# Row 0's total ahead of the exponential, one column block turned a slot later, the last chunk's chain recut, and no relu pass in the first stage

### What is the reference?

```python
h = maximum(layernorm(x), 0)                     # x: 4096 x 128, float32
x = x + hyperbolic_gnn(h, adj, embed, layer, embed_bias, layer_bias)
h = maximum(layernorm(x), 0)
x = x + agnn(h, adj, beta1, beta2)

# hyperbolic_gnn: norms, arctanh and tanh of row norms around two products
#   h = h_add(exp_map(log_map(h) @ embed), embed_bias)
#   neigh = exp_map(adj @ log_map(h))
#   h_add(exp_map(log_map(concat(x, neigh)) @ layer), layer_bias)
# agnn, twice, each followed by leaky(0.3):
#   xn = h / norm(h);  s = beta * (xn @ xn.T)
#   softmax(where(adj > 0, s, -1e9)) @ h
```

### Which lines change?

In the first stage the relu pass is dropped: the transposes read the normalised rows, and the relu is taken by the copy out of PSUM. The products with `web` follow each block of products with `embed`, and `web` itself is computed earlier on VectorE. The adjacency loads wait until all of x is in. In the last chunk, ScalarE runs slot 1 (its second exponential) ahead of the first Tanh, and VectorE runs slot 1 ahead of the product and the split; the chain of small operations that ran unbroken before slot 10 is cut in two around it, the copy to `x_sb` moves behind the squares, and the last block of rows is made between slots 11 and 12 and turned at 12, not 11. Row 5's columns are turned at its last half plus 11, not plus 10. In slots that end row 0, `first_total` runs ahead of the exponential, and `first_flush` behind it. The column copy alternates between two tiles by layer.

```diff
@@ -291,8 +288,8 @@
         LAYER = NH // 2
         NP = NC * (NC - 1) // 2
         row_ending = {r.last: i for i, r in enumerate(rows_of)}
-        LAST_CHUNK_AT = 11
-        turned_at = {LAST_CHUNK_AT: (0, NC - 1), **{rows_of[a].last + 10: (1, a) for a in range(NC)}}
+        LAST_CHUNK_AT = 12
+        turned_at = {LAST_CHUNK_AT: (0, NC - 1), **{rows_of[a].last + (11 if a == 5 else 10): (1, a) for a in range(NC)}}
         columns_before = {n: sum(m < n for m in turned_at) for n in turned_at}
         SUMS_AT = 2 * NC - 1
         SUMS_AT_OF = {4: (0, 1), 5: (2,), 6: (3,), 7: (4,), 8: (5,), 14: (6,), SUMS_AT: (7,)}
...
@@ -317,6 +317,8 @@
         def _(sp):
             for i in range(XP):
                 sp.dma_start(x_sb[:, ts(i, NB // XP), :], x_v[:, ts(i, NB // XP), :]).then_inc(x_in[i], 16)
+
+            sp.wait_ge(x_in[XP - 1], 16)
             def load(k, c):
                 sp.dma_start(ring[:, k, :, :], adj_tiles[k, c, :, :, :]).then_inc(tile_in[k], 16)
...
@@ -405,10 +407,10 @@
             def h_transposes(r):
-                pe.wait_ge(h_ready, r + 1)
+                pe.wait_ge(xs_ready, r + 1)
                 wait(pe, ht_copied, r - 1)
                 for b in range(CB):
-                    last = nc.tensor.transpose(ht_ps[r % 2][:, ts(b, P)], h_sb[:, r * CB + b, :], ident[:, :])
+                    last = nc.tensor.transpose(ht_ps[r % 2][:, ts(b, P)], scr_b[:, r * CB + b, :], ident[:, :])
                 last.then_inc(ht_done, 1)
             h_transposes(0)
...
@@ -421,11 +423,12 @@
                     last = nc.tensor.matmul(g_ps[r % 2][:, b, :], ht_sb[:, ts(r * CB + b, P)], w1[:, 0:F],
                                             start=True, stop=True)
                 last.then_inc(g_done, 1)
-
-            pe.wait_ge(web_made, 1)
-            for b in range(NB):
-                last = nc.tensor.matmul(gb_ps[:, b:b + 1], ht_sb[:, ts(b, P)], web[:, :], start=True, stop=True)
-            last.then_inc(gb_done, 1)
+                if r == 0:
+                    pe.wait_ge(web_made, 1)
+                for b in blocks(r):
+                    last = nc.tensor.matmul(gb_ps[:, b:b + 1], ht_sb[:, ts(b, P)], web[:, :], start=True, stop=True)
+                last.then_inc(gb_done, 1)
+
             pe.wait_ge(weights_in, 16 * 5)
             pe.wait_ge(g_copied, NC)
             for r in range(NC):
...
@@ -771,12 +770,9 @@
                     act.wait_ge(g_copied, NC)
                 nc.scalar.activation(h1_sb[:, ts(r, CB), :], h1_ps[r % 4], ACT.Copy).then_inc(h1_copied, 1)
-            relu(0)
             for r in range(NC):
-                if r + 1 < NC:
-                    relu(r + 1)
                 act.wait_ge(ht_done, r + 1)
-                nc.scalar.activation(ht_sb[:, ds(r * CH, CH)], ht_ps[r % 2], ACT.Copy).then_inc(ht_copied, 1)
+                nc.scalar.activation(ht_sb[:, ds(r * CH, CH)], ht_ps[r % 2], ACT.Relu).then_inc(ht_copied, 1)
                 if r:
                     g_out(r - 1)
             g_out(NC - 1)
...
@@ -811,6 +807,41 @@
                 on(ACT.Tanh, sm(5, CB), sm(4, CB))
                 on(ACT.Copy, x_sb[:, ds(c * CB, CB), :], t1[:, :, :])
+            def asked_for():
+                asks[1] += 1
+                act.wait_ge(asked, asks[0] + asks[1])
+
+            def chunk_squares():
+                asked_for()
+                for b in range(CB):
+                    last = nc.scalar.activation(t3[:, b, :], t1[:, b, :], ACT.Square,
+                                                accum_out=small[:, 2, CB + b:CB + b + 1])
+                last.then_inc(told, 1)
+
+            def chunk_relu(c):
+                asked_for()
+                for b in range(CB):
+                    last = nc.scalar.activation(t2[:, b, :], t1[:, b, :], ACT.Relu, bias=small[:, 3, b:b + 1])
+                last.then_inc(chunk_made, 1)
+                act.wait_ge(chunk_made, 1)
+                for b in range(CB):
+                    last = nc.scalar.activation(t3[:, b, :], t2[:, b, :], ACT.Square,
+                                                accum_out=small[:, 2, CB + b:CB + b + 1])
+                last.then_inc(told, 1)
+                nc.scalar.activation(x_sb[:, ds(c * CB, CB), :], t1[:, :, :], ACT.Copy)
+
+            def chunk_rows(c):
+                asked_for()
+                for b in range(CB):
+                    last = nc.scalar.activation(t2[:, b, :], t2[:, b, :], ACT.Copy, scale=small[:, 1, b:b + 1])
+                last.then_inc(chunk_made, 1)
+                act.wait_ge(chunk_made, 2)
+                for b in range(CB):
+                    last = nc.scalar.activation(t3[:, b, :], t2[:, b, :], ACT.Copy, scale=small[:, 9, b:b + 1])
+                last.then_inc(xn_ready[0], 1)
+                nc.scalar.activation(src[0][:, ds(c * CB, CB), F:2 * F], t2[:, :, :], ACT.Copy, scale=FS)\
+                    .then_inc(told, 1)
+
             def turn(c, parity, first):
                 asks[0], asks[1] = c * ASKS_CHUNK + start, 0
                 gnn_chunk(c, parity, first)
...
@@ -820,26 +851,16 @@
                 c = NC - 1
                 asks[0], asks[1] = c * ASKS_CHUNK + start, 0
-                rows = ds(c * CB, CB)
-
-                def asked_for():
-                    asks[1] += 1
-                    act.wait_ge(asked, asks[0] + asks[1])
-
                 act.wait_ge(agg_tiles, c * NT + NT)
                 act.wait_ge(w_done, c)
                 nc.scalar.activation(at_sq, acc_ps[:, 1, :], ACT.Square)
                 nc.scalar.activation(at_sb, acc_ps[:, 1, :], ACT.Copy).then_inc(at_ready, 1)
                 pause(-1)
+                pause(0)
                 on(ACT.Tanh, sm(5, CB), sm(4, CB))
                 split_columns(0, c - 1, xt_before_ps)
-                pause(0)
                 pause(1)
-                asked_for()
-                for b in range(CB):
-                    last = nc.scalar.activation(t3[:, b, :], t1[:, b, :], ACT.Square,
-                                                accum_out=small[:, 2, CB + b:CB + b + 1])
-                last.then_inc(told, 1)
+                chunk_squares()
                 for i in (2, 3, 4):
                     pause(i)
                 log_terms(sm(4, CB), sm(5, CB), sm(6, CB))
...
@@ -847,27 +868,11 @@
                 on(ACT.Tanh, sm(5, CB), sm(4, CB))
                 for i in (6, 7, 8):
                     pause(i)
-                on(ACT.Copy, x_sb[:, rows, :], t1[:, :, :])
-                asked_for()
-                for b in range(CB):
-                    nc.scalar.activation(t2[:, b, :], t1[:, b, :], ACT.Relu,
-                                         bias=small[:, 3, b:b + 1]).then_inc(chunk_rows, 1)
-                for b in range(CB):
-                    act.wait_ge(chunk_rows, b + 1)
-                    last = nc.scalar.activation(t3[:, b, :], t2[:, b, :], ACT.Square,
-                                                accum_out=small[:, 2, CB + b:CB + b + 1])
-                last.then_inc(told, 1)
+                chunk_relu(c)
                 pause(9)
-                asked_for()
-                for b in range(CB):
-                    last = nc.scalar.activation(t2[:, b, :], t2[:, b, :], ACT.Copy, scale=small[:, 1, b:b + 1])
-                last.then_inc(chunk_rows, 1)
-                act.wait_ge(chunk_rows, CB + 1)
-                nc.scalar.activation(src[0][:, rows, F:2 * F], t2[:, :, :], ACT.Copy, scale=FS).then_inc(told, 1)
-                for b in range(CB):
-                    last = nc.scalar.activation(t3[:, b, :], t2[:, b, :], ACT.Copy, scale=small[:, 9, b:b + 1])
-                last.then_inc(xn_ready[0], 1)
                 pause(10)
+                chunk_rows(c)
+                pause(11)
             turn(0, 0, True)
             turn(1, 1, False)
...
@@ -1024,14 +1029,12 @@
                 act.wait_ge(xt_done[la], c + 1)
                 if la:
                     wait(act, xt_lo[1], c)
-                else:
-                    act.wait_ge(chunk_low, 1)
-                nc.scalar.activation(columns, columns_ps, ACT.Copy).then_inc(columns_out, 1)
+                nc.scalar.activation(columns[la], columns_ps, ACT.Copy).then_inc(columns_out, 1)
             def columns_high(n):
                 la, c = turned_at[n]
                 act.wait_ge(columns_out, columns_before[n] + 1)
-                nc.scalar.activation(xt[la][:, 0, ds(c * CH, CH)], columns, ACT.Copy).then_inc(xt_hi[la], 1)
+                nc.scalar.activation(xt[la][:, 0, ds(c * CH, CH)], columns[la], ACT.Copy).then_inc(xt_hi[la], 1)
             def slot(n):
                 if n % LAYER == SUMS_AT + 1:
...
@@ -1045,14 +1048,16 @@
                 if n - 1 in turned_at:
                     columns_leave(n - 1)
                     columns_high(n - 1)
-                x = at(n - 4)
-                if x and x.off is not None and x.h == 1 and x.a == 0:
+                i, x = row_ending.get(n - 4), at(n - 4)
```

(183 more changed lines are left out.)

2 lines of the change are left out of this document (removed).

### What did one profiled run look like?

The page is one execution under the profiler, slowest core; times in us unless marked ns, Lnnn a source line. Parts: engine busy times, 40 slices in busy tenths (PEclk is TensorE's granted clock), DMA queues, the critical chain, the costliest instruction groups (busy, mean ns, idle before and its releaser), DMA issues.

```text
span 992.1 us, 22921 instructions
## 1 busy us (share of the span) xinstructions
PE 935.3 (94%) x9024; PEld 698.0 (70%) x9024; DVE 819.4 (83%) x2110; ACT 511.4 (52%) x708; POOL 8.0 (1%) x21
## 2 busy tenths in 40 slices
PE   2789999999997989999999999989999999999996
PEld 1754444444444878788888888768878888888885
DVE  7791888888888987788988898988768788888887
ACT  2720211211216575765656677777565565656564
POOL 0000000000000000000000000000000000000000
PEclk9879999999998999999999999999999999999999
DMA  8219888888881444555555655535655556555630
GB/s 343 94 62 312 278 284 277 278 286 298 275 275 43 168 174 177 207 210 219 211 200 195 244 206 192 183 145 187 238 183 212 211 193 245 213 204 205 252 139 36
DMA packets 29971, 207.26 MB, mean 209 GB/s; under 512 B 3632, under 2 KB 4272, under 8 KB 5296
## 3 DMA queue, kind: packets, MB, share of 16 engines
q1 hardware_dynamic: 28224, 203.44, 56.6%
q0 software_dynamic: 640, 2.10, 0.5%
q10 hardware_dynamic: 1008, 0.33, 0.1%
HBM read 203.75 MB, written 2.10 MB: 207 GB/s over the span
## 4 chain that ended last, share of the span: by engine, by line
PE 84%; DVE 8%; ACT 4%; issue 2%; DMA 1%; DVEq 0%; POOL 0%; SPq 0%; POOLq 0%; ACTq 0%
PE acc_ps L463 20%; PE s_ps L614 17%; PE s_ps L600 10%; PE acc_ps L667 6%; PE acc_ps L663 6%; PE acc_ps L665 6%; PE acc_ps L644 5%; PE acc_ps L640 5%; PE acc_ps L642 5%; PE acc_ps L427 1%; DVE work L1604 1%; ACT work L971 1%; DMA x_sb<-in_x 1%; ACT set L764 1%; PE s_ps L441 1%
## 5 line engine op out<-in xcount | busy, mean ns | idle before, releaser
L971 ACT ACTIVATE work<-s_ps,beta_bias,beta_scale 128x1024 f32<-128x1024 f32 x144 | 173.5, 1205 | 223.2 <-PE s_ps L614 223.2
L463 PE MATMUL acc_ps<-ring,set 128*128 128x512 f32 x512 | 225.6, 600 | 3.1 <-DVE set L1230 3.1
L1622 DVE SCALAR_TENSOR_TENSOR h_all<-ring,s_ps 128x1024 f32<-128x1024 f32 x112 | 136.6, 1220 | 69.9 <-PE s_ps L600 69.1
L463 PEld LDWEIGHTS acc_ps<-ring,set 128*128 128x128 f32 x512 | 97.3, 192 | 120.8 <-issue 117.8
L1604 DVE TENSOR_TENSOR work<-work 128x1024 f16<-128x1024 f32 x96 | 132.5, 1380 | 5.4 <-ACT work L981 5.4
L981 ACT ACTIVATE work<-work 128x1024 f16<-128x1024 f32 x96 | 131.5, 1369 | 3.1
L1612 DVE SCALAR_TENSOR_TENSOR work<-ring,work 128x1024 f32<-128x1024 f32 x96 | 116.7, 1215 | 0.0
L614 PE MATMUL s_ps<-xt 128*128 128x512 f16 x432 | 107.6, 385 | 6.3 <-ACT work L971 5.5
L614 PE MATMUL s_ps<-set 128*128 128x512 f16 x432 | 105.3, 379 | 2.6 <-ACT t L1029 2.1
L663 PE MATMUL acc_ps<-set,work 128*128 128x129 f16 x576 | 103.5, 220 | 4.6 <-DVE accs L1639 2.7
L663 PE MATMUL acc_ps<-src,work 128*128 128x129 f16 x576 | 102.9, 219 | 1.9 <-ACT accs L995 1.9
(11 more groups left out here) (254 smaller groups left out, 1726.1 us busy)
## 6 DMA issues: line engine op xcount, KB each, us to landing
ring<-in_adj_t SPq DMA_DIRECT2D x192, 1024.0 KB, 5.0
x_sb<-in_x SPq DMA_DIRECT2D x4, 512.0 KB, 7.3
out<-x_sb POOLq DMA_DIRECT2D x8, 256.0 KB, 2.5
w<-in_layer ACTq DMA_DIRECT2D x2, 64.0 KB, 8.7
w<-in_embed ACTq DMA_DIRECT2D x1, 64.0 KB, 4.2
eb<-in_embed_bias ACTq DMA_DIRECT2D x1, 64.0 KB, 7.0
lb<-in_layer_bias ACTq DMA_DIRECT2D x1, 64.0 KB, 11.3
beta<-in_beta ACTq DMA_DIRECT2D x2, 0.5 KB, 14.6
```

The source lines that it names most:

```text
L463: last = nc.tensor.matmul(agg, v_sb[:, jb, :], ring[:, k, b, :], start=jb == 0, stop=jb == NB - 1)
L971: nc.scalar.activation(values[x.n % VR], score_ps, ACT.Exp, bias=beta_bias[:, x.la:x.la + 1], scale=beta_scale[:, x.la:x.la + 1]).then_inc ...
L1622: V.scalar_tensor_tensor(turned[x.off % MR].rearrange("p (b j) -> p b j", b=CB), ring[:, x.mir_tile % AR, :, ds(x.h * HB * P, HB * P)], 0. ...
```

### How fast was the old version?

| | |
|---|---|
| median of 3 runs | 994.79 us (993.76 to 995.32) |
| profiled execution | 993.61 us, span 992.1 us |
| PE busy | 935.3 us (94%) |
| DVE busy | 819.4 us (83%) |
| ACT busy | 511.4 us (52%) |
| DVE busy, 310 to 320 us | 9.45 of 10 us |
| PE granted clock, 38 to 49 us | 0.75 |
| PE granted clock, 310 to 320 us | 0.68 |

### What was expected?

TensorE was taken to bound the kernel from the first aggregation on. Terms 3.3 + 1.8 + 1.2 + 1.5 + 0.7 = 8.5 us, cut to 7.3 us for neighbouring waits, gave 987.5 us, range 984.0 to 991.0 us.

### Did it help?

The kernel now needs 1.3% less time.

The kernel after takes 981.03 us (median of 4 runs, 980.83 to 981.71), beside 994.27 us for the kernel before (median of 4, 992.55 to 995.32): 13.24 us less, ratio 0.987 with an interval of 0.9853 to 0.9887. The profiled execution of after has a span of 980.1 us, 12.0 us less than the 992.1 us of before.

The account below looks back on a forecast made before the run.

Parts of the forecast that it names:

- the first stage: Before the aggregation: relu passes leave ScalarE's loop, TensorE paces it with the small products; last squares maybe no earlier; 0.7 us.
- row 5's later turn: Column copy waits 2.1 us where ScalarE has averages and squares in one slot; a slot later ScalarE is free; 1.8 us.
- The second exponential: Last chunk: TensorE's 4.2 us wait behind the Tanh mostly turns into a wait for nearly full VectorE; 1.2 us gained.
- as the prediction had feared: First stage, strongest way to the other side: interleaved small products delay the last squares by over 2 us; time 996 us.
- Row 0's total ahead of the exponential: Both layers: row 1's first own sum waits 1.9 us for the total's copy, 3.8 us together; most goes, 3.3 us.
- The discount for a delayed exponential: In row 0's total: the copy moved ahead delays the exponential a little, so 3.3 us is taken of 3.8 us.
- The chain cut around the tenth slot: TensorE waits 3.0 us for the low half; the copy and five small steps ahead of it move away; 1.5 us.
- The discount for neighbouring waits: Over the whole sum: neighbouring waits take up part of the 8.5 us, so 7.3 us less is forecast.
- The loads of the adjacency matrix held back until x is in: At the kernel's start: x may land a little sooner; no size given.

### Why was the prediction wrong?

**The direction was right, the sizes too small.** The forecast was 7.3 us less, 987.5 us. The kernel took 981.03 us, 13.24 us less than 994.27 us. The main cause of the measured gain is that TensorE's waits were removed or shortened at four places (8.8 us of the 12.0 us by which the profiled span fell) and that the attention starts earlier (3.9 us). The steps that failed are three terms of the sum: the first stage was put at 0.7 us and gave 3.9 us in the pair of profiles, row 5's later turn was put at 1.8 us and gave 3.4 us, and 1.2 us were taken off for waits that overlap, which did not happen. The second exponential missed the other way, 1.2 us forecast and -0.9 us in the pair.

In what follows a half is one of the 144 pieces of the attention, and its time is read at the start of its exponential.

**The first stage: forecast 0.7 us, measured 3.93 us in the pair of profiles.** The prediction said that TensorE would set the pace of the loop once the web products are in it, that VectorE waited only 1.5 us for these products, and that the last squares might come no earlier. TensorE did set the pace, but at full clock it needs 2.18 us for a block (eight web passes take 0.79 us of it), where ScalarE needed 2.53 us. So the last squares came 2 us earlier, and the wait for the web products went as well. The 9.50 us for the 64 web passes behind the loop would have given 1.19 us for eight, and with that 2.58 us for a block, no faster than ScalarE, but over half of that time ran at half clock (the granted clock from 38 to 49 us was 0.75).

The size depends on the execution. Another profile with the same code up to there had TensorE at half pace until about 31 us; its last squares came 2.8 us later than before, as the prediction had feared, and its attention started at 300.60 us, only 0.2 us earlier than the 300.79 us of before. With both parts of this stage alone in the kernel before, the attention started 2.05 us earlier in the profile, and the median fell from 995.17 to 990.43 us. With the relu pass dropped alone the median fell from 995.37 to 989.94 us, though in the profile the start of the aggregation moved by only 0.62 us, because the web products behind the loop then ran almost wholly at half clock and took 11.68 us. With the web products moved alone it fell to 992.95 us, which is not clear of the noise, and the aggregation started 1.58 us earlier. How the gain divides between the two is not settled by this. The 1.5 us was itself the smallest of three: in two other profiles with the first stage as it was, VectorE waited 2.9 and 3.4 us for the web products.

**Row 5's columns turned later: forecast 1.8 us, measured 3.4 us.** The term was taken from the wait alone, 2.1 us in the trace before. With this move alone in the kernel before, the three halves around it took 14.84 us instead of 18.25 us, and the median fell from 995.37 to 991.95 us. In the trace before the wait is followed by 3.4 us at half clock (granted clock 0.57 from 661 to 665 us); with the move the clock stays at 1.00. So the wait cost 1.3 us beyond its own length. The Trainium skill, "TensorE: Matmul & The Clock Gate", Part 1 (the HAM clock gate), says that the throttled state is the default and activity releases it. The trace agrees behind this wait, with its 0.57, but not behind every wait: around the two waits of 1.9 us for row 0's total the granted clock of before stays at 1.00 (396 to 412 us, and again in layer 2).

**Row 0's total ahead of the exponential: forecast 3.3 us, measured 4.0 us.** The whole of both 1.9 us waits went, and a little more. With the total moved (and the second exponential early) in the kernel before, the same stretches gave 2.03 us per layer. The discount for a delayed exponential was not needed: in the kernel after, ScalarE still waited 0.70 us for scores between the copy of the total and the next exponential.

**The chain cut around the tenth slot: forecast 1.5 us, measured 1.35 us in the two profiles,** and the wait of 3.0 us fell to 1.5 us. Here a part was missed that this pair does not show. Halves 10 to 12 took 13.45 us in the profile before. In four of the five other profiles with the old cut they took 15.07 to 15.13 us, with 3.4 us at half clock behind the 3.0 us wait; in both profiles with the new cut they took 12.10 and 12.14 us without such a stretch. Against those four the cut is worth 3.0 us. It was not run alone, and that the shorter wait keeps the clock up was seen in two profiles only.

**The second exponential ahead of the first Tanh: forecast 1.2 us, measured -0.86 us in the pair of profiles.** The step that most of the 4.2 us wait would turn into waits for VectorE was right: from 290 to 325 us TensorE's waits for exponentials fell from 5.5 to 2.7 us, and its waits for VectorE of 0.6 us or more rose from 1.6 us (1.0 + 0.6) to 4.6 us (1.9 + 1.2 + 0.9 + 0.6), so that the sum went from 7.1 to 7.3 us. That something would be left over was not shown. The same move in the kernel before gained 0.81 us, in a trace without a half-clock stretch there. Its value lies within about 1 us of nothing.

**The discount for neighbouring waits: forecast 1.2 us, measured none.** The places lie tens of microseconds apart, and the differences between the exponentials' starts add up without loss: what half 21 had gained was still there at half 75.

**The loads of the adjacency matrix held back until x is in:** the prediction allowed that x lands a little sooner. The second group of statistics starts at 8.07 us in both traces, so nothing of it shows there. This was not run alone, and neither was the column copy that alternates between two tiles.

Of the parts tried alone, the medians give 4.7 us (first stage), 5.4 us (total and second exponential) and 3.4 us (row 5), 13.5 us together, and the cut around slot 10 comes on top. That is somewhat more than the 13.24 us measured, within what these medians can tell.

### What carries over to other kernels?

Price a wait of TensorE by the wait and by the granted clock of the microseconds behind it, in more than one profile where there are several, and take the duration of a matmul that is to be moved from a stretch at the clock that it will meet. Waits that lie far apart on a saturated engine add up in full. A change that makes TensorE busy without a gap in a short first stage also ties that stage to when the clock rises, so its gain has to be read from several executions and not from one pair of profiles.

### What did the runs show of the hardware that was not expected?

Waits of 3.0 and 2.1 us on an otherwise busy TensorE were followed by about 3.4 us at the 1.2 GHz level. The 2.1 us wait had it in all five profiles of kernels that kept this wait; the 3.0 us wait had it in four profiles out of six, so the same code differs between executions by 1.65 us (halves 10 to 12, 13.45 or about 15.1 us). The two waits of 1.9 us for row 0's total had none in the profile before. This is likely part of why the kernel before spreads over 990.74 to 997.15 us in 19 runs on one chip: the mean granted clock was 0.989 in the two fastest of them and 0.980 in the two slowest. The kernel after, which has neither wait at that length, ran from 980.83 to 981.71 us in four; with only the second exponential put back it ran from 981.70 to 984.72 us in four.

The moment at which TensorE reaches full pace in the first stage also differs. With the same code, its transposes began at 18.84 us in one profile and at 19.05 us in the other, and eight web passes took 0.79 us from 22.4 us on in the first, but 1.50 us up to 28.6 us in the second. That moved the start of the attention by 3.7 us.
